# GpSimd parts the row maxima ahead of the bias repair of the high queries, and the prologue is put in another order

### What does this kernel compute?

```python
q = q * (1.0 / hd) ** 0.5
scores = einsum('bhqd,bhkd->bhqk', q, k)
dist = clip(pos[None, :] - pos[:, None], -127, 127) + 127
R = E[dist]
scores = scores + einsum('bhqd,kqd->bhqk', q, R)
attn = softmax(scores, axis=-1)
out = einsum('bhqk,bhkd->bhqd', attn, v)
x = x + out @ Wo.T
```

```python
s = x @ Win + bin_
h = relu(s[..., None] * W1 + b1)          # 64 x 16
x = x + 0.5 * ((einsum('btmh,mh->btm', h, W2) + b2) @ Wout + bout)
```

### Which lines change?

In every unit GpSimd parts the maxima (max_rests) ahead of the repair of the high queries' bias (fix of quarters 2 and 3). In the prologue: keys 0 are loaded in two transfers instead of four; the queries of units 2 and 3 are loaded behind the stores of unit 1; two stores of unit 3 go between the stores of the second sequence's parts; GpSimd repairs the bias of unit 0 ahead of the copies of unit 1, and the high half of unit 1 behind rests_of_parts; the transposition of the second sequence moves ahead of the slots, its projections are put one piece to a slot, and the copies and cuts that follow them are moved to suit.

```diff
--- before.py
+++ after.py
@@ -83,7 +83,7 @@
 
 
 FAR = tuple((sc, t) for sc in range(QT) for t in (2, 3))
-FAR_FIRST = 6
+FAR_FIRST, FAR_NEXT = 6, 9
 
 
 def staged_in(n):
@@ -538,16 +538,17 @@
             load_q(1)
             sp.wait_ge(k_stored, PARTS_STORED)
             sp.wait_ge(pads_written, 48)
-            load_k(0, 0)
-            load_k(0, 1)
-            load_q(2)
+
+            for base in (0, HB):
+                sp.dma_start(k_set[base:base + KM, 0, :, :], k_rows[0, :, :, 0, :]).then_inc(k_loaded[0], 16)
             for quarter in range(4):
                 store_qe(0, quarter)
             load_skewed(0, 0)
             load_skewed(0, 1)
-            load_q(3)
             for quarter in range(4):
                 store_qe(1, quarter)
+            load_q(2)
+            load_q(3)
 
             sp.wait_ge(g_ready, 2)
             sp.wait_ge(v_in_psum, 1)
@@ -563,13 +564,16 @@
             sp.wait_ge(x_new, 4)
             load_skewed(2, 0)
             for i in range(3):
+                if i == 1:
+                    store_qe(3, 0)
+                if i == 2:
+                    store_qe(3, 1)
                 sp.wait_ge(*((q_cut_by_act, i + 1) if i < 2 else (q_rest_by_pool, 2)))
                 store_q(1, i)
                 sp.wait_ge(*((k_cut_by_act, i + 1) if i < 2 else (k_rest_by_pool, 2)))
                 store_k(1, i)
             sp.wait_ge(v_in_psum, 2)
             load_skewed(2, 1)
-            store_qe(3, 0)
 
             for v in range(UNITS):
                 if v % 2 == 0 and 4 <= v + 2 < UNITS:
@@ -579,7 +583,8 @@
                 if 1 <= v and v + 2 < UNITS:
                     load_skewed(v + 2, 1)
                 if v + 3 < UNITS:
-                    store_qe(v + 3, 1)
+                    if v:
+                        store_qe(v + 3, 1)
                     store_qe(v + 3, 2)
                 if v % 2 == 1 and v + 3 < UNITS:
                     load_k((v + 3) // 2, 0)
@@ -708,20 +713,22 @@
             clear_rest(0, 1)
             rstd_of(3)
             for quarter in range(4):
+                fix(0, quarter)
+            for quarter in range(4):
                 keep_last(1, quarter)
-            for quarter in range(4):
-                fix(0, quarter)
             pool.wait_ge(g_ready, 2)
             pool.wait_ge(v_in_psum, 1)
             pool.wait_ge(k_split_step, 4)
             for half in range(2):
                 clear_rest(1, half)
-            for quarter in range(4):
+            for quarter in range(2):
                 fix(1, quarter)
             for quarter in range(4):
                 keep_last(2, quarter)
             max_rests(0)
             rests_of_parts()
+            for quarter in range(2, 4):
+                fix(1, quarter)
             pool.wait_ge(x_new, 4)
             clear_rest(2, 0)
             for quarter in range(2):
@@ -735,13 +742,11 @@
                 if v + 3 < UNITS:
                     keep_last(v + 3, 1)
 
-                if v == 0:
-                    max_rests(1)
+                if v + 1 < UNITS:
+                    max_rests(v + 1)
                 if v + 2 < UNITS:
                     for quarter in range(2, 4):
                         fix(v + 2, quarter)
-                if 0 < v and v + 1 < UNITS:
-                    max_rests(v + 1)
                 if v + 3 < UNITS:
                     for quarter in range(2, 4):
                         keep_last(v + 3, quarter)
@@ -875,13 +880,11 @@
                     stage_qe(j)
                 if n in (AT_SLOT, AT_SLOT + 1):
                     attention_rows(n - AT_SLOT)
-                if n == -S_LEAD + 1:
-                    xn_t_copy(3)
                 if n == -S_LEAD + 2:
                     scale_q(1)
-                if n == -S_LEAD + 3:
+                if n == -S_LEAD + 5:
                     shift_k(1)
-                if n == -S_LEAD + 4:
+                if n == -3:
                     cut(0)
                 if n == -1:
                     cut(1)
@@ -900,6 +903,7 @@
 
             for j in range(Q_FIRST):
                 stage_qe(j)
+            xn_t_copy(3)
             for n in range(-S_LEAD, SLOTS + 1):
                 slot(n)
 
@@ -1128,9 +1132,7 @@
                         score_max(n + S_LEAD, t)
                 if (n + S_LEAD) % QT == QT - 1 and n + S_LEAD < SLOTS:
                     unit_max((n + S_LEAD) // QT)
-                if n == -S_LEAD:
-                    xn_t_copy(3)
-                if n == -S_LEAD + 5:
+                if n == -S_LEAD + 8:
                     place_v(1)
                 if n == NORM_SLOT:
                     dve.wait_ge(t_filled, T_DONE[UNITS - 3])
@@ -1146,11 +1148,12 @@
                 score_max(sc, t)
             residual(1, x1_of[1])
             moments(3, x1_of[1])
-            for sc, t in FAR[FAR_FIRST:FAR_FIRST + 2]:
+            for sc, t in FAR[FAR_FIRST:FAR_NEXT]:
                 score_max(sc, t)
             normalised(3, x1_of[1])
-            for sc, t in FAR[FAR_FIRST + 2:]:
+            for sc, t in FAR[FAR_NEXT:]:
                 score_max(sc, t)
+            xn_t_copy(3)
             for n in range(-S_LEAD, SLOTS + 2):
                 slot(n)
 
@@ -1236,13 +1239,15 @@
 
             def second_batch(n, t):
 
-                piece = 4 * (n + S_LEAD) + t
-                if piece in (5, 7):
-                    project_q(1, [(piece - 5) // 2])
-                if piece in (9, 11):
-                    project_k(1, [(piece - 9) // 2])
-                if 13 <= piece < 17:
-                    project_v(1, range(2 * (piece - 13), 2 * (piece - 13) + 2))
+                if t != 1:
+                    return
+                if n + S_LEAD in (1, 2):
+                    project_q(1, [n + S_LEAD - 1])
+                if n + S_LEAD in (3, 4):
+                    project_k(1, [n + S_LEAD - 3])
+                if n + S_LEAD in (5, 6):
+                    first = 4 * (n + S_LEAD - 5)
+                    project_v(1, range(first, first + 4))
 
             pe.wait_ge(ident_ready, 1)
             transposes(0)
@@ -1281,7 +1286,8 @@
                 h, qt, tiles = score_tile(sc, t)
                 rows = slice(HB * g, HB * g + KS)
                 if sc % (2 * QT) == 0 and t == (0 if sc else 2):
-                    pe.wait_ge(k_loaded[ks], 16 * K_LOADS * (u // 2 // KSETS + 1))
+
+                    pe.wait_ge(k_loaded[ks], 16 * K_LOADS * (u // 2 // KSETS + 1) - (32 if ks == 0 else 0))
                 wait_bank(pe, entry)
                 for places, kt, variant, count, step in steps_of(runs_of(tiles, qt)):
                     out = ps[:, entry[1], P * places[0]:P * (places[0] + count)]
@@ -1409,8 +1415,6 @@
                             project_out(c, entry[1], s_filled)
                     together(n, t)
                     second_batch(n, t)
-                if n == -S_LEAD:
-                    transposes(3)
                 if n == -1:
                     pe.wait_ge(q_scaled, 4)
                     pe.wait_ge(k_shifted, 4)
@@ -1438,12 +1442,13 @@
             for i in range(FAR_FIRST):
                 far(i)
             widen(1)
-            qe(8)
-            qe(9)
-            for i in range(FAR_FIRST, len(FAR)):
+            for i in range(FAR_FIRST, FAR_NEXT):
                 far(i)
-                if i >= len(FAR) - 6:
-                    qe(i - len(FAR) + Q_FIRST)
+            for j in range(8, Q_FIRST):
+                qe(j)
+            for i in range(FAR_NEXT, len(FAR)):
+                far(i)
+            transposes(3)
             pe.wait_ge(v_ready, QT)
             for n in range(-S_LEAD, SLOTS + 2):
                 slot(n)
```

### What does the profiler show before the change?

How to read it: one execution, slowest core, us unless ns; L and a number is a source line. 1 busy time by engine, 2 the same in 40 slices (tenths; PEclk the granted TensorE clock), 3 DMA queues, 4 the chain that set the end, 5 groups by cost and what they waited for, 6 DMA issues and landing times.

```text
span 556.2 us, 12795 instructions
## 1 busy us (share of the span) xinstructions
PE 477.9 (86%) x4656; PEld 244.9 (44%) x4656; DVE 439.1 (79%) x1123; ACT 390.2 (70%) x731; POOL 211.6 (38%) x435
## 2 busy tenths in 40 slices
PE   2984667795999799799979997997999999999566
PEld 1442223352555355445535543554455554443422
DVE  5878584884899699779959995997799899867573
ACT  1863332684899699689959995996899777888043
POOL 5910139774424453333335334433333450120030
PEclk9998556577999899889979997999899999999758
DMA  4007898689949587695959595776859540000011
GB/s 120 1 1 218 246 354 290 205 264 314 285 132 312 169 279 234 193 272 169 312 172 335 155 283 186 244 236 191 276 160 324 175 156 4 4 2 1 0 38 39
DMA packets 82281, 102.18 MB, mean 184 GB/s; under 512 B 4890, under 2 KB 78330, under 8 KB 82218
## 3 DMA queue, kind: packets, MB, share of 16 engines
q1 hardware_dynamic: 81426, 100.86, 58.0%
q10 hardware_dynamic: 792, 0.50, 0.4%
HBM read 61.52 MB, written 39.44 MB: 182 GB/s over the span
## 4 chain that ended last, share of the span: by engine, by line
PE 54%; DMA 15%; DVE 13%; POOL 7%; ACT 5%; issue 4%; SPq 1%; DVEq 0%; ACTq 0%; POOLq 0%
PE ps L1331 15%; DMA bias<-qe_dram 11%; PE ps L1308 9%; PE ps L1317 9%; PE ps L1291 7%; PE ps L1201 4%; DVE far_max L1074 2%; DVE score_copy L1071 2%; POOL bias L668 2%; ACT probs L857 2%; PE ps L1272 2%; DMA qe_dram<-qe_stage 2%; DMA k<-k_rows 2%; POOL bias L664 1%; DVE bias L984 1%
## 5 line engine op out<-in xcount | busy, mean ns | idle before, releaser
L857 ACT ACTIVATE probs<-ps 128x512 f32<-128x512 f32 x512 | 279.2, 614 | 65.5 <-PE ps L1317 64.8
L1074 DVE TENSOR_REDUCE far_max<-ps 128x1 f32<-128x512 f32 x256 | 174.4, 687 | 35.2 <-PE ps L1291 33.7
L1291 PE MATMUL ps<-k,q 48*128 48x512 bf16 (+3 forms) x704 | 192.4, 348 | 10.0 <-DVE far_max L1074 5.3
L1308 PEld LDWEIGHTS ps<-ident,bias 64*128 64x128 f32 x1408 | 127.6, 143 | 121.1 <-ACT probs L857 93.4
L1071 DVE CUSTOM_DVE_ANT_0 score_copy<-ps,bias 128x512 bf16<-128x512 f32 x256 | 166.1, 685 | 14.7 <-PE ps L1291 10.1
L1317 PE MATMUL ps<-q,k 51*128 51x128 bf16 (+3 forms) x896 | 177.1, 296 | 0.0
L1308 PE MATMUL ps<-ident,bias 64*128 64x64 f32 x1408 | 163.2, 237 | 6.6 <-ACT qe_stage L850 5.6
L1331 PE MATMUL ps<-probs,v_all 128*32 128x512 f32 x1024 | 142.0, 628 | 1.8 <-ACT probs L857 1.6
L664 POOL TENSOR_SCALAR_AFFINE_SELECT bias<-bias 128x384 f32<-128x384 f32 (+1 forms) x64 | 37.1, 580 | 172.7 <-DMA bias<-qe_dram 172.7
L850 ACT COPY qe_stage<-ps 128x512 f32<-128x512 f32 x128 | 73.8, 584 | 38.6 <-PE ps L1272 31.6
L1317 PEld LDWEIGHTS ps<-q,k 51*128 51x128 bf16 x896 | 73.8, 102 | 0.0
(11 more groups left out here) (102 smaller groups left out, 363.1 us busy)
## 6 DMA issues: line engine op xcount, KB each, us to landing
bias<-qe_dram SPq DMA_DIRECT2D x64, 768.0 KB, 7.0
qe_dram<-qe_stage SPq DMA_DIRECT2D x64, 512.0 KB, 8.7
q<-q_rows SPq DMA_DIRECT2D x32, 192.0 KB, 5.6
k<-k_rows SPq DMA_DIRECT2D x32, 102.0 KB
bias<-in_x SPq DMA_DIRECT2D x2, 512.0 KB, 6.0
out<-bias SPq DMA_DIRECT2D x4, 256.0 KB, 2.5
q_rows<-bias SPq DMA_DIRECT2D x1, 768.0 KB, 3.6
q_rows<-late_rows SPq DMA_DIRECT2D x1, 768.0 KB, 8.5
```

Of the source, the lines that this page charges most:

```text
L857: act.activation(probs[:, 4 * (n % 2) + t, :], ps[:, from_bank, :], ACT.Exp).then_inc(t_freed, 1)
L1074: dve.tensor_reduce(far_max[:, par, tile:tile + 1], ps[:, from_bank, :], AX_X, ALU.max).then_inc(s_freed, 1)
L1291: yield pe.matmul(out, q_set[rows, s, h, P * qt:P * qt + P], keys, start=True, stop=True)
L1308: yield pe.matmul(out_all[:, h, 64 * i:64 * i + 64], bias[rows, s, h, qt, w:w + P], ident[rows, 64 * g:64 * g + 64], is_transpose=True, st ...
```

### What were the times without the change?

| | |
|---|---|
| time, median of 3 (lowest to highest) | 556.95 us (556.83 to 557.96) |
| profiled execution, time and span | 558.27 us, 556.2 us |
| TensorE busy | 477.9 us (86%) |
| VectorE busy | 439.1 us (79%) |
| ScalarE busy | 390.2 us (70%) |
| GpSimd busy | 211.6 us (38%) |
| largest shares of the chain that ended last | TensorE 54%, DMA 15%, VectorE 13%, GpSimd 7%, ScalarE 5% |
| bias loads in that chain | 11% |

### What did the forecast say?

TensorE was taken to set the pace, stopping in about every second unit for the maxima. Gains of 17.5 + 5 + 3 = 25.5 us gave 531.5 us; predicted 532 us, range 525 to 542.

### What happened to the run time?

Faster: a run takes 7.1% less time than it did.

The kernel after takes 518.88 us (median of 4, 517.29 to 521.77), the kernel before beside it 557.46 us (556.83 to 564.38); the ratio is 0.929, 95% interval 0.920 to 0.938. The profiled execution has a span of 520.0 us against 556.2. The forecast was 532 us, 525 to 542: the direction was right and the gain, 38.6 us, is half as large again as the 25.5 us of the sum.

What follows compares the result with a forecast made beforehand.

Steps and rivals of the forecast that it cites:

- the 25.5 us of the sum: Whole kernel: predicted gain, 17.5 us of waits for the maxima, 5 us behind the store, 3 us elsewhere in the prologue.
- GpSimd's place for the maxima: Steady units: TensorE waits 17.5 us in 7 places for maxima parted after the bias repair; all should go.
- a little more: TensorE in the steady units: fewer stalls may return some additional time through a higher granted clock; no size counted.
- The 0.65 of full for 4 us: TensorE's granted clock after the stall, read as a sign that fewer stalls may return a little more.
- the 25.00 us taken for a unit without a stall: Steady stretch, 237 to 262 us: TensorE busy 24.93 us of 25.00, VectorE 22.12, so TensorE sets the pace.
- The stall behind the store: Prologue, 128 to 133 us: TensorE stands 5.6 us behind ScalarE's copy to qe_stage, which awaits a store; 5 us counted.
- The 3 us counted for the rest of the prologue: Earlier prologue: gain from GpSimd repairing the first bias before unit 1's four copies, and the key load in two pieces.
- VectorE's wait of 2.46 us for the first repaired bias: Prologue: VectorE idles because GpSimd takes the four copies of unit 1 first; part of the 3 us counted.
- The give-back that the forecast feared: Steady units: VectorE, ScalarE and transfers stand close behind TensorE and may take back part of the gain; no size given.
- The forecast's path to a slower time: Prologue: later second-batch cut holds GpSimd in rests_of_parts, unit 1's high bias misses its reader; some 562 us, slower 0.04.

### Why the time came out below the forecast

The main cause of the 38.6 us is that TensorE no longer stops in mid-attention: five waits for GpSimd to part the row maxima, one in every second unit, and one wait behind a store, each with slow work behind it. Parting the maxima ahead of the bias repair took the kernel alone from 559.98 to 529.49 us; the earlier stores alone took it to 551.3 us; the two together, with the prologue otherwise as before, to 519.68 us, the same as the whole change beside it (519.56 us).

- That GpSimd's place for the maxima stalls TensorE, and that hoisting it takes the whole stall away at no cost, was right. The total wait fell from 17.5 to 0.3 us, and the later repair of the high bias made nobody wait: all units between the first and the twelfth copy of the output take 22.5 us.
- The step that failed is a size: the forecast priced a stall by its idle time (17.5 us in all) and left the clock at "a little more". In the five long units TensorE's idle time is 16.8 us (unit lengths less busy time), but these units are 28.1 us longer than five unstalled ones. The rest, some 11.5 us, is in its busy time, 123.8 us for the same matmuls that take 112.3 in five unstalled units, because the granted clock fell from full to 0.50, that is from 2.4 to 1.2 GHz, in each idle stretch of 2.9 to 3.7 us or just behind it, and work went on at that level for some microseconds. The Trainium skill bears on this in "TensorE: Matmul & The Clock Gate", Part 1: "the default state is throttled, and activity releases the throttle". By that rule a stall costs its idle time and then slow work; the trace agrees, with 16.8 and 11.5 us. Two rows were misread. The 0.65 of full for 4 us followed the shortest of the five stalls, where the slow work cost 1.5 us; the others cost 2.3 to 2.6 us each. And the 25.00 us taken for a unit without a stall (237 to 262 us) begin in the slow work behind one, at a mean clock of 0.94; an unstalled unit takes 22.5 us, and against that length a long unit shows the price of its stall whole.
- That the slow clock, and not the memory traffic or the other engines, is the cause was tested: the kernel before with the five waits filled by 60 useless matmuls each, GpSimd's order untouched, took 549.07 us instead of 559.98, with the clock at 1.00 through all of these units and the long ones 1.9 us shorter in the mean. They were still 18.6 us longer than five unstalled units, which is the matmuls put in (17.6 us) and what was left of the waits; TensorE's own matmuls took the 22.5 us a unit that they take without a stall.
- The stall behind the store (5.6 us, counted as 5) was worth 7.9 us, for the same reason: unit 0 went from 30.5 to 22.6 us, 5.5 us of it idle time and 2.4 us of it busy time (24.89 against 22.53 us) at a low clock.
- The 3 us counted for the rest of the prologue were not there. VectorE's wait of 2.46 us for the first repaired bias did go, but VectorE reached that bias at 86.45 instead of 83.81 us. It came to this stretch 0.95 us later, a copy and a wait of 0.8 us for TensorE were put ahead of the read, and its normalisation took 4.87 us instead of 2.13: GpSimd, whose repair had been moved forward, was executing beside it all the time. The maxima of unit 0 were turned 3.4 us earlier all the same (102.29 against 105.71 us), and that lead was lost again before the first weighing: it came 13.4 to 14.0 us behind the turning in the three executions with the rearranged prologue, and 9.9 us behind it in the five without. Part of the loss is a new wait of 1.9 us for the rows of maxima, two transfers of 12 KB that travel while the DMA engines are busy 0.91 of the time (103 to 115.7 us; 0.77 before). Where the rest of it went was not isolated.
- The corrected sum is 28.1 + 7.9 + 0 = 36.0 us, against 36.2 us between the two spans. The give-back that the forecast feared by VectorE, ScalarE and the transfers did not come: units without a stall had the same 22.5 us before and after.

The forecast's path to a slower time, a late repair of unit 1's high bias, did not open: GpSimd did wait 4.6 us for ScalarE's cut and repaired that block from 110.95 to 115.23 us, and unit 0 still took 22.6 us.

### What carries over to other kernels?

Price a stall by comparing whole units with and without it, not by the idle time in the table of waits: here 16.8 us of waits cost 28.1 us. Before counting a wait in the prologue, ask which work is next on that engine, what the others will then be doing beside it, and whether the first product of the main loop really comes earlier. And in an in-order list, put a small piece that another engine waits for ahead of a wait for a transfer whose reader is far off.

### What did the runs show of the hardware?

An idle stretch of TensorE of 3.3 us (231.5 to 234.7 us of the kernel before), in otherwise dense work, was followed by a granted clock of 0.50 (1.2 GHz) up to 238 us and 0.75 in the mean of the next 4 us, before it was 1.00 again. With this and the four like it (2.9 to 3.7 us) filled with matmuls whose results were thrown away, the clock stayed at 1.00 and the kernel was 10.9 us faster in the medians (7.8 us by the lengths of the long units and those behind them, 6.7 us between the spans of the profiled executions). The first of the five stalls, 2.9 us of idle time, cost 1.5 us in slow work, the others 2.3 to 2.6 us.

Eight VectorE instructions that write 128x128 float32 from 128x128 float32 took 4.87 us (4.88 in one) in the three executions in which GpSimd repaired the bias beside them, and 2.13 us in the five in which it stood idle for most of that time. The maxima that VectorE takes out of PSUM right behind them took 0.61 us each in both. That GpSimd's work is the cause is inferred from this overlap and was not tested by itself.
